# Single-row fetches through a byte view of the table, for 19 groups of edges instead of 14

## The edit

Two index arrays are multiplied by 640 on DVE during the set-up, so that they hold byte offsets; SP and ACT read the table through a flat view of bytes. SP loads 16 offsets into registers at a time instead of 4 and fetches row by row, as ACT does. SP fetches nine groups instead of six, ACT ten instead of eight. With 21 raw groups, 766 of 806 groups are left to GpSimd, where there were 771.

```diff
-NROW = 6
-RB = 4
-NACT = 8
+NROW = 9
+RB = 16
+NACT = 10
...
+    TB = T.bitcast(u8).rearrange("(o n) c -> o (n c)", o=1)
...
         def main_weights():
...
+            V.wait_ge(s_si, 16)
+            V.tensor_scalar(src_row[:, :, :], src_row[:, :, :], 4.0 * C, None, ALU.mult).then_inc(s_by, 1)
+            V.wait_ge(s_sa, 16)
+            V.tensor_scalar(src_act[:, :, :], src_act[:, :, :], 4.0 * C, None, ALU.mult).then_inc(s_by, 1)
...
-            def rows(i, b):
...
-                regs = [SP.alloc_register(f"row{i}_{b}_{k}") for k in range(RB)]
-                SP.load(regs, src_row[p:p + 1, c, :])
-                for k in range(RB):
-                    t, n = divmod(b * RB + k, 128)
-                    v = bass.RuntimeValue.of_register_unchecked(regs[k]).with_bounds(min_val=0, max_val=NP - 1)
-                    SP.dma_start(lone[i % 2][n:n + 1, t, :], T[bass.ds(v, 1), :]).then_inc(s_rw[i], 16)
...
+            def row(i, n):
...
+                        SP.wait_ge(s_by, 2)
...
+                if n % RB == 0:
+                    c, p = divmod((i * GE + n) // RB, 128)
+                    held_sp[:] = [SP.alloc_register(f"row{i}_{n}_{k}") for k in range(RB)]
+                    SP.load(held_sp, src_row[p:p + 1, c, :])
+                t, p = divmod(n, 128)
+                v = bass.RuntimeValue.of_register_unchecked(held_sp[n % RB]).with_bounds(min_val=0, max_val=(NP - 1) * 4 * C)
+                SP.dma_start(lone[i % 2][p:p + 1, t, :].bitcast(u8), TB[:, bass.ds(v, 4 * C)]).then_inc(s_rw[i], 16)
+                SP.free_register(held_sp[n % RB])
...
-                        AC.wait_ge(s_sa, 16)
+                        AC.wait_ge(s_by, 2)
...
-                v = bass.RuntimeValue.of_register_unchecked(held[n % RA]).with_bounds(min_val=0, max_val=NP - 1)
-                AC.dma_start(lone_act[p:p + 1, i % 2, t, :], T[bass.ds(v, 1), :]).then_inc(s_rwa[i], 16)
+                v = bass.RuntimeValue.of_register_unchecked(held[n % RA]).with_bounds(min_val=0, max_val=(NP - 1) * 4 * C)
+                AC.dma_start(lone_act[p:p + 1, i % 2, t, :].bitcast(u8), TB[:, bass.ds(v, 4 * C)]).then_inc(s_rwa[i], 16)
```

More of the change, by code:

```diff
@@ L76, in build @@
 def build(nc, a, n_nodes, n_edges):
-    f32, i32, f32r = mybir.dt.float32, mybir.dt.int32, mybir.dt.float32r
+    f32, i32, u8 = mybir.dt.float32, mybir.dt.int32, mybir.dt.uint8
     ALU = mybir.AluOpType
@@ L230, in build @@
         s_sa = sem("s_sa")
+        s_by = sem("s_by")
         s_rg = [sem(f"s_rg{b}") for b in range(NRB)]
@@ L877, in load_raw @@
                 SP.dma_start(back[:, r % 2, :, :].rearrange("p t c -> p (t c)"), W[r, :, :]).then_inc(s_rl[r % 2], 16)
-            def rows(i, b):
-                if b == 0:
+            held_sp = []
+            def row(i, n):
+                if n == 0:
                     if i == 0:
-                        SP.wait_ge(s_si, 16)
+                        SP.wait_ge(s_by, 2)
                         SP.wait_ge(s_tp, 2 * NQ)
@@ L888, in rows, with rows_at @@
                         SP.wait_ge(s_p, 2 * ROW[i - 2] + 2)
-                c, p = divmod(i * (GE // RB) + b, 128)
-                regs = [SP.alloc_register(f"row{i}_{b}_{k}") for k in range(RB)]
-                SP.load(regs, src_row[p:p + 1, c, :])
-                for k in range(RB):
-                    t, n = divmod(b * RB + k, 128)
-                    v = bass.RuntimeValue.of_register_unchecked(regs[k]).with_bounds(min_val=0, max_val=NP - 1)
-                    SP.dma_start(lone[i % 2][n:n + 1, t, :], T[bass.ds(v, 1), :]).then_inc(s_rw[i], 16)
[L896 to L901, removed]
+                if n % RB == 0:
[6 more added lines that the diff above has]
+                SP.free_register(held_sp[n % RB])
+            def rows_at(g):
                 for i, h in enumerate(ROW):
@@ L904, in batches @@
                     if lo <= g < hi:
-                        n = GE // RB
-                        out += [(i, b) for b in range((g - lo) * n // (hi - lo), (g + 1 - lo) * n // (hi - lo))]
-                return out
+                        for n in range((g - lo) * GE // (hi - lo), (g + 1 - lo) * GE // (hi - lo)):
+                            row(i, n)
             load_e4(0)
@@ L927, in build @@
                     store_rows(j)
-                for i, b in batches(g):
-                    rows(i, b)
+                rows_at(g)
                 for c in range(NCH):
```

## What the kernel has to compute

```python
h = relu(layernorm(x))
l0, l1 = linear(h)                      # the "table": one row of 160 floats per node
y0, y1 = l0[edge_src], l1[edge_src]     # one table row per edge: the gather
w = relu(edge_length_embedded @ W_fc1) @ W_fc2
m0 = w0 * y0 * e0                       # four products per edge, m1 to m3 alike
s0 = segment_sum(m0, edge_dst)          # s1 to s3 alike
out = x + si(h) + 0.5 * second_linear(s0, s1, s2, s3)
```

## The kernel as it stood

| | before |
|---|---|
| median of 3 runs | 3993.29 us |
| profiled execution, its own time | 3994.23 us |
| its span | 3990.3 us |
| GpSimd (POOL) busy | 2996.3 us (75%) |
| TensorE (PE) busy | 3419.6 us (86%) |
| VectorE (DVE) busy | 2055.0 us (51%) |
| ScalarE (ACT) busy | 1071.0 us (27%) |
| granted TensorE clock, mean | 0.819 |

### One profiled run, no edit

One profiled execution on the slowest core, in us unless ns is written; L12 is line 12 of the kernel. 1 busy time (PEld: TensorE's weight loads), 2 busy tenths in 40 slices (PEclk: granted clock), 3 DMA queues, 4 the chain that ended last, 5 costly groups with the idle time before them and its releaser, 6 DMA issues.

```text
span 3990.3 us, 79986 instructions
## 1 busy us (share of the span) xinstructions
PE 3419.6 (86%) x17464; PEld 1994.6 (50%) x17464; DVE 2055.0 (51%) x7424; ACT 1071.0 (27%) x2487; POOL 2996.3 (75%) x3171
## 2 busy tenths in 40 slices
PE   6788888888888888888888888888988888888888
PEld 5444545455544545455545554555545454445544
DVE  7454555455445555545555555555555554545554
ACT  5222222222222222222222222222222222222222
POOL 6777777777777777777777777777777777777776
PEclk8788888788778888778887888878788787878877
DMA  9555555555555555556555555555555555555554
GB/s 318 143 146 143 136 151 138 146 146 138 137 143 141 140 146 137 137 143 149 140 146 136 147 138 144 140 144 141 143 145 136 146 141 146 137 145 138 146 144 120
DMA packets 732079, 582.48 MB, mean 146 GB/s; under 512 B 397562, under 2 KB 655438, under 8 KB 731214
## 3 DMA queue, kind: packets, MB, share of 16 engines
q1 hardware_dynamic: 568800, 308.24, 28.6%
q0 software_dynamic: 152016, 259.69, 27.2%
q10 hardware_dynamic: 10782, 9.37, 0.8%
HBM read 421.88 MB, written 155.04 MB: 145 GB/s over the span
## 4 chain that ended last, share of the span: by engine, by line
POOL 43%; DMA 18%; issue 16%; PE 15%; DVE 8%; ACTq 0%; ACT 0%; SPq 0%; DVEq 0%; POOLq 0%
POOL R L839 42%; DMA R<-l_table,src 17%; DVE R L1082 5%; PE bank L658 4%; PE bank L1161 4%; DVE R L1079 3%; PE bank L1174 2%; PE bank L1151 2%; POOL ZD L278 1%; PE bank L701 1%; DMA raw_rows<-ZD 0%; ACTq L1010 0%; PE bank L681 0%; DMA x<-in_xp 0%; PE bank L409 0%
## 5 line engine op out<-in xcount | busy, mean ns | idle before, releaser
L839 POOL DMA_INDIRECT R<-l_table,src x3083 | 2914.5, 945 | 939.9 <-issue 822.2
L1079 DVE TENSOR_TENSOR R<-bank,R 128x256 f32<-128x256 f32 x1584 | 668.9, 422 | 1809.9 <-DMA R<-l_table,src 1199.7
L1161 PE MATMUL bank<-w,hs 100*128 100x192 f32 x6446 | 1495.5, 380 | 90.3 <-DVE R L1082 83.8
L1161 PEld LDWEIGHTS bank<-w,hs 100*128 100x128 f32 x6446 | 1248.4, 223 | 473.8 <-issue 438.0
L1174 PE MATMUL bank<-R 128*32 128x320 f32 x6448 | 714.6, 519 | 392.7 <-DVE R L1082 387.0
L1082 DVE TENSOR_TENSOR R<-bank,R 128x192 f32<-128x192 f32 x3168 | 967.3, 347 | 0.0
L951 ACT ACTIVATE E<-bank 128x320 f32<-128x320 f32 x806 | 352.3, 437 | 2244.3 <-PE bank L1174 1496.2
L1151 PE MATMUL bank<-ea,w1s 10*100 10x512 f32 x1612 | 543.9, 756 | 8.4 <-DMA ea<-in_ea_p 7.6
L945 ACT ACTIVATE hs<-bank 100x512 f32<-100x512 f32 x806 | 435.9, 594 | 272.8 <-PE bank L1151 272.4
L1174 PEld LDWEIGHTS bank<-R 128*32 128x32 f32 x6448 | 147.8, 116 | 626.7 <-issue 625.6
L658 PE MATMUL bank<-ZD 128*128 128x448 f32 x776 | 424.7, 704 | 5.1 <-issue 5.1
(11 more groups left out here) (111 smaller groups left out, 855.1 us busy)
## 6 DMA issues: line engine op xcount, KB each, us to landing
s_tiles<-E SPq DMA_DIRECT2D x806, 160.0 KB
lone_act<-l_table ACTq DMA_DIRECT2D x4096, 0.6 KB
R<-l_table,src POOLq DMA_INDIRECT x3083
ea<-in_ea_p SPq DMA_DIRECT2D x403, 96.0 KB
ZD<-s_tiles SPq DMA_DIRECT2D x392, 96.0 KB, 2.4
ZD<-s_tiles SPq DMA_DIRECT2D x97, 320.0 KB
psc<-l_table SPq DMA_DIRECT2D x1536, 0.6 KB
H<-l_table SPq DMA_DIRECT2D x1536, 0.6 KB
```

The lines of the kernel that those rows point to most:

```text
L839: PL.indirect_dma_start(out=Y[:, g % NB, t, :], out_offset=None, in_=T, in_offset=bass.IndirectOffsetOnAxis(ap=src[:, k:k + 1], axis=0),). ...
L1079: V.tensor_tensor(p[:, :, :, 0:64], w[:, :, 0:128].rearrange("p t (s c) -> p t s c", s=2), y[:, :, 0:64].unsqueeze(2).to_broadcast([128, n ...
L1161: m = PE.matmul(b[:, o * 192:(o + 1) * 192], hs[:, g % 4, t * 128:(t + 1) * 128], w2[:, :], start=True, stop=True, skip_group_check=True)
```

## A guess before measuring

GpSimd's 3083 back-to-back gathers were taken to set the end; 20 fewer at 1.250 us save 25.0 us, with start and tail unchanged: 3993.3 - 25.0 = 3968.3 us. Predicted 3968 us, 3962 to 3977 in 8 of 10 cases.

## Measured

Run time went down by 0.67%.

The changed kernel takes 3967.12 us (median of 4 runs, 3966.32 to 3967.29), the kernel before 3993.22 us beside it (4 runs). The ratio is 0.9933 with a 95% interval of 0.9916 to 0.9950, so 26.1 us or 0.67% are gained, clear of the uncertainty. The span of the profiled execution goes from 3990.3 to 3962.3 us.

A forecast was written before the change was run, and what follows sets the result against it.

The forecast's parts named there:

- the number of GpSimd gathers: GpSimd's back-to-back line of gathers: five groups fewer are 20 gathers at 1.250 us, 25.0 us less.
- DVE and the engines behind it have room: Behind the gathers: DVE waits 1199.7 us for gathers to land, so the engines behind have room.
- the set-up costs nothing: Start of the kernel: two small DVE multiplications run while GpSimd does its raw gathers, so the start stays.
- the fetches fit on the queues: SP and ACT queues: about 0.30 us a fetch, about 7 a group, 2.1 of 4.8 us; both fit.
- the two savings that the prediction counted as worth nothing: Queues: loads of sixteen and the flat view only shorten the queue's share by some register work, none on the path.
- The named risk: ACT queue: byte-view fetches take twice as long to issue, about 1.2 ms more, ending near 4270 us; slower: chance 0.05.

## Review

### Why the prediction was right, and where one step failed

**The main cause is the number of GpSimd gathers: 20 fewer at 1.250 us each, 25.0 us of the 26.1 us measured.** The gathers run back to back before and after, with no wait over 0.3 us, and the last one starts at 3944.4 us instead of 3969.2 us. Two runs show it from both sides. The changed kernel with five groups gathered by GpSimd as well took 3992.2 us, as the kernel before (3992.3 us beside it), although everything else of the change was there. The kernel before, with the gathers of five groups left out and nothing put in their place, took 3969.4 us. The 1.1 us that are left are not explained apart from the scatter.

**Right: DVE and the engines behind it have room.** The prediction read this from DVE's 1199.7 us of waits for gathers. After the change these are 1165.3 us, 34 us less, in a main loop that is 25 us shorter, so they kept up.

**Right: the set-up costs nothing.** The two multiplications take 181 ns each at 47 us, while GpSimd is still at its raw gathers; the first table gather starts at 115.8 us (116.0 before).

**Right, but for a reason that was not seen: the fetches fit on the queues.** The prediction said that a fetch costs SP and ACT about 0.30 us, that 7 of them take 2.1 of the 4.8 us of a group, that both fit, and that the byte view and the loads of sixteen only save some register work off the path. This is the step that failed. With SP fetching nine groups and ACT ten, but by row numbers, and SP with loads of four, as before the change, the kernel took 4213.8 us, 221 us more than before. The sum was made of instruction durations; it left out the gaps between instructions, the register loads, and all of SP's other work. By that sum this kernel, too, would have come to 3968 us. So the number came out right for the changed kernel because the change held the two savings that the prediction counted as worth nothing, and that part is luck.

On SP's timeline before the change, a load of four registers takes 0.54 us and four fetches behind it 1.5 us; a load of sixteen takes 1.27 us, and seven fetches by byte offset take 2.2 us, with a load among them 3.5 us. Worked out from these and from the starts on the timelines, a fetch costs SP about 0.56 us in the old form and about 0.41 us in the new one. SP's other work comes to about 1.3 us a group by the same timelines: a store of the sums each group, an edge load every second, nine tile loads of 0.53 us about every eighth. With 512 fetches in 74 or 75 groups, the dense stretches of the new plan, the old form needs 6.9 x 0.56 + 1.3 = 5.2 us, the new one 6.9 x 0.41 + 1.3 = 4.1 us, and a group has 4.8 us. These two sums are estimates; the old form is over the limit. Before the change SP had at most 4.8 fetches a group, which makes 4.0 us by the same prices, and it fitted. The sums show the side of the limit and not the size of the loss: 0.4 us too much in each of the 372 groups of these stretches is some 150 us, and the kernel lost 247 us against the changed one. SP's waits for the sums that it stores, its slack, tell the same: 908.6 us before the change, 702.9 us after it, 249.2 us in the kernel that took 4213.8 us.

It was SP: with row numbers put back on ACT alone the changed kernel took 3967.4 us, with row numbers and loads of four put back on SP alone 4190.1 us. How a late SP reaches GpSimd is seen in the kernel that took 4213.8 us: in one place TensorE idles 14.94 us in front of the matmuls whose tiles SP loads, DVE stops with it, the six buffers run out, and GpSimd stands still for 3.56 us. Over the whole span GpSimd's idle time is 248.7 us longer than in the changed kernel, and the span 252.3 us. SP's two savings are needed together for the whole gain: with the loads of sixteen alone the kernel took 4001.9 us and with the byte offsets alone 3993.2 us, beside 3997.6 us for the kernel before.

**The named risk pointed at the wrong engine and the wrong cost.** The prediction feared that a fetch through bytes would take twice as long on ACT. It takes 235 ns as before; the queue that was near its limit was SP, and the byte view is one of the two things that helped it. The 4270 us that the prediction gave for this case don't follow from its 1.2 ms by any step that it states, and no run here had such fetches.

The Trainium skill ("Perfetto Trace Analysis", section "DMA Optimizations") says that balancing DMAs over sync, scalar and GpSimd may help where descriptor generation is the bottleneck. The runs agree, 26.1 us for five groups moved off a GpSimd that gathers from start to end, but only with a receiving queue that keeps up with its other duties: with the dearer fetches the same move cost 221 us.

### What to carry to other kernels

Where one engine works back to back from start to end with no wait over an issue gap, the gain of taking work from it is the count times the distance from start to start (here 25.0 us by that sum and 26.1 us measured), as long as nothing else takes its place as the limit. The queue that receives the work has to be budgeted as well, by the distance from start to start on its own timeline with its register loads and all other duties in order, and for its densest stretch, not by the durations of its instructions or by an average. A change that is worth nothing alone (here the cheaper fetches with the old groups, 3991.4 against 3992.3 us) can be what makes the other half possible.

### What the runs showed of the hardware that was not expected

A register load takes less time per register the more registers it loads. SP's loads from SBUF, of four registers before the change and of sixteen after it (count, ns min/median/max, first and last start):

```profile
L891 SPq TENSOR_LOAD <-src_row x768: 305/540/916, 142.2 to 3831.4; - x192
```

```profile
L900 SPq TENSOR_LOAD <-src_row x288: 1160/1266/1587, 140.4 to 3794.8; - x144
```

At the median these are 135 and 79 ns a register. The Trainium skill ("Runtime: NRT & Kernel Launch", section "Instruction fetch mechanics") gives about 200 ns a register even in bulk, for a load that the same page tells of as one from HBM; no run here loads registers from HBM, and for SBUF the measured numbers decide.

In these runs TensorE starts slowly after it has stood idle, and yet the kernel that leaves it idle more has the higher mean clock. The matmuls that place the sums, in the kernel that took 4213.8 us (new groups, old code) and in the changed kernel:

```profile
L658 PE MATMUL bank<-ZD x776: 539/954/1116, 216.9 to 4200.6; 128*128 128x448 f32 x194
```

```profile
L664 PE MATMUL bank<-ZD x776: 539/540/1116, 216.5 to 3951.4; 128*128 128x448 f32 x194
```

Four stretches of the first kernel, before, in and behind the hole of 14.94 us (stretch, its length, busy us and count of PE, PEld, DVE, ACT, POOL, then granted TensorE clock, DMA share, GB/s):

```profile
2044.00:2048.00 4.00, 3.83 (x28) 1.87 (x28) 2.65 (x11) 0.84 (x2) 2.93 (x4) 1.00 0.35 93
2048.20:2063.00 14.80, 0.00 (x0) 0.00 (x0) 1.51 (x6) 1.85 (x4) 11.14 (x13) 0.58 0.71 167
2063.00:2069.00 6.00, 5.92 (x12) 3.13 (x13) 0.00 (x0) 0.36 (x1) 3.70 (x4) 0.61 0.42 115
2069.00:2080.00 11.00, 10.79 (x75) 6.96 (x74) 7.00 (x25) 3.53 (x10) 6.70 (x8) 1.00 0.36 96
```

The granted clock was 1.00 (2.4 GHz) before the hole, 0.58 in it, 0.61 in the 6 us behind it, most of that stretch at the lower level (1.2 GHz), and 1.00 again after. So a late tile load costs the wait and then slower matmuls for some microseconds. Over the whole span it is the other way round: the mean granted clock is 0.849 in the kernel with the holes and 0.825 in the changed kernel, and TensorE is busy for 3127.4 us against 3394.2 us with as many matmuls (17464).
